# Spilled rows of a graph attention kernel: the third spill block of a tile shared with the tile in front

## The diff under test

A tile has two blocks of its own (OWN = 2) and two chained ones: block 2 of tile t is the same gather as block 3 of tile t - 1. Where tile t - 1 overflows its block 2, the rest goes to the head of the next tile's block 2, and the base of each tile says how much of its block 2 the tile in front has taken. So the first half gathers 14 + 2 + 1 blocks for each tile, and one more behind the last tile. The chained gather is issued fifth of a tile's, behind the indices of its spill blocks; the dot products of the spilled rows of tile t - 1 wait for the chained gathers of tile t - 1 and tile t. The number of blocks in the maps stays four. In the second half the chained rows go through a ring of four buffers. In VectorE's step the spill map stands ahead of the sort and the spill probabilities behind the lists; the columns found from the codes are made a step earlier, behind the spill indices and ahead of the spilled dot products; on TensorE the maps come ahead of the weighted sum.

```diff
--- before.py
+++ after.py
@@ -37,10 +37,12 @@
 SLOTS = 40
 SPILL = SLOTS - PRIMARY
 PART = PRIMARY // 2
-OWN = 3
-BLOCKS = OWN + 1
-GATHERS = PRIMARY + BLOCKS
-SHARE = 8
+OWN = 2
+BLOCKS = OWN + 2
+GATHERS = PRIMARY + OWN + 1
+CHAIN = GATHERS - 1
+CHAIN_AT = 4
+RING = 4
 KEEP = 8
 EXTRA = 8
 FOLD = 8
...
@@ -169,8 +170,8 @@
         masked_row = adj_sb[:, 0, :].bitcast(F32)
         key_row = adj_sb[:, 1, :].bitcast(F32)
         bad = key_row[:, 0:4 * TILES].rearrange("p (k t) -> p k t", t=TILES)
-        shared_keys = weighed[:, 0:3, :].rearrange("p a d -> p (a d)")[:, 0:2 * ROW].rearrange("p (g r) -> p g r", g=2)
-        shared_weighed = weighed[:, 4:6, :]
+        ring_keys = weighed[:, 0:5, :].rearrange("p a d -> p (a d)")[:, 0:RING * ROW].rearrange("p (g r) -> p g r", g=RING)
+        chain_weighed = weighed[:, 5:9, :].rearrange("p (b c) d -> p b c d", b=2)
         blocks = weighed[:, 0:4, :]
         turned_sb = weighed[:, 4:8, :]
         acc = weighed[:, 8, :]
...
@@ -458,7 +459,7 @@
                 sp.wait_ge(adj_in[b], half * 32 + (16 if b else 0))
                 if not isinstance(t, int) or t >= 4:
                     sp.sem_inc(settled, 1)
-                    sp.wait_ge(spill_gathered[b], half * (16 * BLOCKS) - 16 * BLOCKS)
+                    sp.wait_ge(spill_gathered[b], half * (16 * OWN) - 16 * OWN)
                 sp.sem_inc(settled, 1)
                 sp.dma_start(adj_sb[:, b, N // 2:N], adj[bass.ds(t * P, P), N // 2:N]).then_inc(adj_in[b], 16)
 
@@ -522,6 +523,14 @@
             nc.gpsimd.iota(row_iota[:, :], [[P, BLOCKS]], base=0, channel_multiplier=1,
                            allow_small_or_imprecise_dtypes=True).then_inc(iotas, 1)
 
+            def chain(t, b, idx):
+                pool.wait_ge(spill_idx_ready, min(t + 1, TILES))
+                pool.sem_inc(settled, 1)
+                pool.indirect_dma_start(
+                    out=keys[:, b, CHAIN, 0:D], out_offset=None, in_=ks,
+                    in_offset=bass.IndirectOffsetOnAxis(ap=idx, axis=0)
+                ).then_inc(chain_in[b], 16)
+
             def gather(t, half, b):
                 pool.wait_ge(idx_ready, t + 1)
                 if t >= 2:
@@ -529,16 +538,18 @@
                     pool.wait_ge(part_weighed, t - 1)
                 pool.sem_inc(settled, 1)
                 for s in range(PRIMARY):
-                    if s == PART and t >= 2:
-                        pool.wait_ge(weighted, t - 1)
-                        pool.sem_inc(settled, 1)
+                    if s == CHAIN_AT and t >= 1:
+                        if t >= 2:
+                            pool.wait_ge(weighted, t - 1)
+                            pool.sem_inc(settled, 1)
+                        chain(t, b, idx_all[:, t, CHAIN:CHAIN + 1])
                     pool.indirect_dma_start(
                         out=keys[:, b, s, 0:D], out_offset=None, in_=ks,
                         in_offset=bass.IndirectOffsetOnAxis(ap=idx_all[:, t, s:s + 1], axis=0)
                     ).then_inc(early_gathered[b] if s < EARLY else late_gathered[b], 16)
-                pool.wait_ge(spill_idx_ready, t + 1)
-                pool.sem_inc(settled, 1)
-                for s in range(PRIMARY, GATHERS):
+                if t == 0:
+                    chain(t, b, idx_all[:, t, CHAIN:CHAIN + 1])
+                for s in range(PRIMARY, PRIMARY + OWN):
                     pool.indirect_dma_start(
                         out=keys[:, b, s, 0:D], out_offset=None, in_=ks,
                         in_offset=bass.IndirectOffsetOnAxis(ap=idx_all[:, t, s:s + 1], axis=0)
@@ -546,23 +557,29 @@
 
             for t in range(TILES):
                 gather(t, t // 2, t % 2)
+            pool.wait_ge(weighted, TILES - 1)
+            pool.sem_inc(settled, 1)
+            chain(TILES, 0, idx_last[:, :])
 
             with pool.If(sparse(pool) == 0):
 
                 for b in range(2):
                     pool.wait_ge(stored[b], 16 * (TILES // 2))
                 pool.wait_ge(y_ready, TILES)
+
+                def ring(t, idx):
+                    pool.indirect_dma_start(
+                        out=ring_keys[:, t % RING, :], out_offset=None, in_=wh_dram,
+                        in_offset=bass.IndirectOffsetOnAxis(ap=idx, axis=0)
+                    ).then_inc(ring_in[t % RING], 16)
 
                 def gather2(t, half, b):
                     if t >= 2:
                         pool.wait_ge(T["y_ready"], t - 1)
                     pool.sem_inc(settled, 1)
-                    if t % SHARE == 0:
-                        g = t // SHARE
-                        pool.indirect_dma_start(
-                            out=shared_keys[:, g % 2, :], out_offset=None, in_=wh_dram,
-                            in_offset=bass.IndirectOffsetOnAxis(ap=shared_idx[:, g:g + 1], axis=0)
-                        ).then_inc(shared_in[g % 2], 16)
+                    if t == 0:
+                        ring(0, idx_all[:, 0, CHAIN:CHAIN + 1])
+                    ring(t + 1, idx_all[:, t + 1, CHAIN:CHAIN + 1] if t < TILES - 1 else idx_last[:, :])
                     for s in range(PRIMARY, PRIMARY + OWN):
                         pool.indirect_dma_start(
                             out=keys[:, b, s, :], out_offset=None, in_=wh_dram,
...
@@ -652,7 +668,8 @@
                         done.then_inc(part_weighed, 1)
                 act.wait_ge(pf_done, t + 1)
                 for c in range(BLOCKS):
-                    last = act.activation(weighed[:, PRIMARY + c, :], keys[:, b, PRIMARY + c, 0:D], ACT.Copy,
+                    rows = keys[:, b, PRIMARY + c, 0:D] if c <= OWN else keys[:, 1 - b, CHAIN, 0:D]
+                    last = act.activation(weighed[:, PRIMARY + c, :], rows, ACT.Copy,
                                           scale=prob_spill[:, b, c, 0:1])
                 last.then_inc(weighted, 1)
 
@@ -802,7 +819,6 @@
 
             def sort_codes(t, half, b, prev=None):
 
-                candidates(t, half, b)
                 dve.wait_ge(cand_done, t + 1)
                 dve.sem_inc(settled, 1)
                 if prev is None:
@@ -826,8 +842,9 @@
                                              ALU.mult, ALU.add))
                 mark(nc.vector.tensor_scalar(code_pos[:, :], code_int[:, :], POS - 1, None, ALU.bitwise_and))
 
-            def lists(t, half, b, prev=None, last=None):
-
+            def found_cols(b):
+
+                dve.wait_ge(dve_chain, count[0])
                 mark(nc.vector.max(multi[:, :], rest[:, :]))
 
                 link(nc.vector.scalar_tensor_tensor(top_col[:, :], top_base[:, :], float(N + (FOLD - 1) * POS),
@@ -845,11 +862,10 @@
                 link(nc.vector.scalar_tensor_tensor(
                     grid_found[:, :], grid_bits[:, :, :].rearrange("p k s -> p (k s)"), 0.0,
                     grid_cols[:, :, :].rearrange("p k s -> p (k s)"), ALU.is_gt, ALU.mult))
-                mark(nc.vector.max(found[:, SLOTS - KEEP:SLOTS - KEEP + EXTRA], grid_found[:, :]))
-                written = count[0]
-                if last is not None:
-                    spill_prob(*last)
-                dve.wait_ge(dve_chain, written)
+                link(nc.vector.max(found[:, SLOTS - KEEP:SLOTS - KEEP + EXTRA], grid_found[:, :]))
+
+            def lists(t, half, b, prev=None):
+
                 if prev is None:
                     largest(cols[:, b, KEEP:SLOTS], found[:, :])
                 else:
@@ -870,12 +886,13 @@
                 mark(nc.vector.tensor_copy(end_all[:, t, 0:2], ps_end[:, 0:2]))
                 link(nc.vector.tensor_scalar(end_all[:, t, 2:4], ps_end[:, 0:2], float(OWN * P), base_all[:, t:t + 1],
                                              ALU.max, ALU.add))
-                mark(nc.vector.tensor_tensor(shift[:, b, OWN:BLOCKS], row_iota[:, OWN:BLOCKS], base_all[:, t:t + 1],
-                                             ALU.subtract))
-                if (t + 1) % SHARE:
-                    link(nc.vector.tensor_scalar(over[:, :], ps_end[:, 2:3], float(OWN * P), float(-OWN * P), ALU.max,
-                                                 ALU.add))
-                    mark(nc.vector.tensor_tensor(base_all[:, t + 1:t + 2], base_all[:, t:t + 1], over[:, :], ALU.add))
+                mark(nc.vector.tensor_scalar(shift[:, b, OWN:BLOCKS], row_iota[:, OWN:BLOCKS], base_all[:, t:t + 1],
+                                             None, ALU.subtract))
+                if t < TILES - 1:
+                    link(nc.vector.tensor_scalar(over[:, :], ps_end[:, 2:3], float(OWN * P), base_all[:, t:t + 1],
+                                                 ALU.max, ALU.add))
+                    mark(nc.vector.tensor_scalar(base_all[:, t + 1:t + 2], over[:, :], float(OWN * P + P),
+                                                 float(-OWN * P - P), ALU.max, ALU.add))
                 make_map(t, b).then_inc(map_ready, 1)
 
             def make_map(t, b):
@@ -910,12 +927,18 @@
                 for c in range(BLOCKS):
```

(145 more changed lines are left out.)

1 line of the change is left out of this document (removed).

## The program it belongs to

```python
# layer 0
scores = leaky_relu(einsum('nd,md->nm', x, ks), 0.2)
attn   = softmax(where(adj > 0, scores, -9e15), axis=1)
x      = layernorm(x + einsum('nm,md->nd', attn, ks))
# layer 1
Wh = (x @ W).reshape(N, H, D)                    # N = 8192, H = 4, D = 32
e  = leaky_relu(s_src[:, None, :] + s_dst[None, :, :], 0.2)
attention = softmax(where(adj[:, :, None] > 0, e, -9e15), axis=1)
x  = layernorm(x + elu(einsum('ijh,jhd->ihd', attention, Wh).reshape(N, H * D)))
```

## Baseline

| | |
|---|---|
| median of 3 runs | 2927.58 us (2927.14 to 2929.17) |
| the profiled execution's own time | 2915.26 us |
| its span | 2913.5 us |
| GpSimd (POOL) busy | 2150.2 us, 74% |
| VectorE (DVE) busy | 1838.6 us, 63% |
| TensorE (PE) busy | 1735.0 us, 60% |
| ScalarE (ACT) busy | 1044.3 us, 36% |
| mean granted TensorE clock | 0.737 |

### One profiled run, no edit

How to read it: one execution, slowest core, us unless ns; L and a number is a source line. 1 busy time by engine, 2 the same in 40 slices (tenths; PEclk the granted TensorE clock), 3 DMA queues, 4 the chain that set the end, 5 groups by cost and what they waited for, 6 DMA issues and landing times.

```text
span 2913.5 us, 40084 instructions
## 1 busy us (share of the span) xinstructions
PE 1735.0 (60%) x10050; PEld 1503.0 (52%) x10050; DVE 1838.6 (63%) x10720; ACT 1044.3 (36%) x2247; POOL 2150.2 (74%) x2257
## 2 busy tenths in 40 slices
PE   4777777777777777777753454444444444444444
PEld 2666656666566565666643443444444444444444
DVE  5887777777777777878734544545545445445454
ACT  4666666666666666666520000000000000000000
POOL 4777777777777777777747777777777777777775
PEclk7878888888878888788766666666666666666666
DMA  8766776677666776667312222222222222222222
GB/s 302 278 231 242 255 255 231 230 251 257 245 231 235 254 254 239 230 241 258 109 37 56 58 56 57 58 56 58 57 56 58 56 57 57 56 57 58 56 57 46
DMA packets 118720, 432.21 MB, mean 148 GB/s; under 512 B 41152, under 2 KB 65984, under 8 KB 101952
## 3 DMA queue, kind: packets, MB, share of 16 engines
q1 hardware_dynamic: 46656, 281.37, 24.9%
q0 software_dynamic: 71936, 149.71, 21.3%
HBM read 422.40 MB, written 8.52 MB: 148 GB/s over the span
## 4 chain that ended last, share of the span: by engine, by line
POOL 41%; issue 21%; DVE 15%; PE 11%; DMA 11%; ACT 1%; SPq 0%; DVEq 0%; POOLq 0%; ACTq 0%
POOL keys L572 22%; POOL keys L535 10%; DMA keys<-in_L_gnn_ks_dram,idx_all 8%; POOL keys L567 5%; POOL keys L542 4%; PE ps_y L1437 3%; DVE prod L939 3%; PE ps_y L1329 3%; DMA keys<-wh_rows,idx_all 2%; DMA adj_sb<-in_adj_dram 1%; DVE keys L1136 1%; PE ps_xs L1309 1%; DVE cols L795 1%; PE ps_spill L1296 1%; DVE found L797 1%
## 5 line engine op out<-in xcount | busy, mean ns | idle before, releaser
L535 POOL DMA_INDIRECT keys<-in_L_gnn_ks_dram,idx_all x896 | 855.8, 955 | 306.7 <-issue 258.7
L572 POOL DMA_INDIRECT keys<-wh_rows,idx_all x896 | 857.6, 957 | 273.0 <-issue 267.6
L1437 PE MATMUL ps_y<-keys,ident 128*128 128x128 f32 x1764 | 351.6, 389 | 323.7 <-DVE weighed L1165 323.7
L1437 PEld LDWEIGHTS ps_y<-keys,ident 128*128 128x128 f32 x1764 | 339.4, 300 | 339.5 <-DVE weighed L1165 175.7
L591 ACT ACTIVATE hit<-adj_sb 128x8192 bf16<-128x8192 int32 x63 | 442.3, 7021 | 26.8 <-DMA adj_sb<-in_adj_dram 26.8
L1414 PE MATMUL ps_score<-prob,to_spill 128*128 128x104 f32 x512 | 130.3, 435 | 436.1 <-ACT prob L698 436.1
L1116 DVE TENSOR_TENSOR e<-keys,src_all 128x56 f32<-128x56 f32 x64 | 16.0, 250 | 573.7 <-DMA keys<-wh_rows,idx_all 573.7
L1414 PEld LDWEIGHTS ps_score<-prob,to_spill 128*128 128x128 f32 x512 | 114.1, 328 | 447.1 <-ACT prob L698 447.1
L694 ACT ACTIVATE to_row<-ps_toT 128x512 f32<-128x512 f32 x64 | 38.2, 597 | 750.5 <-PE ps_toT L1316 750.5
L542 POOL DMA_INDIRECT keys<-in_L_gnn_ks_dram,idx_all x256 | 242.8, 949 | 78.0 <-issue 65.8
L1329 PEld LDWEIGHTS ps_y<-weighed,ident 128*128 128x128 f32 x1764 | 292.7, 263 | 3.3 <-ACT weighed L655 3.2
(11 more groups left out here) (174 smaller groups left out, 3666.0 us busy)
## 6 DMA issues: line engine op xcount, KB each, us to landing
adj_sb<-in_adj_dram SPq DMA_DIRECT2D x126, 2048.0 KB
keys<-in_L_gnn_ks_dram,idx_all POOLq DMA_INDIRECT x1152
keys<-wh_rows,idx_all POOLq DMA_INDIRECT x1088, 2.6
wh_rows<-wh_sb SPq DMA_DIRECT2D x64, 66.0 KB
adj_sb<-in_adj_dram SPq DMA_DIRECT2D x4, 1024.0 KB, 9.0
x_sb<-in_x_dram SPq DMA_DIRECT2D x64, 64.0 KB
out_dram<-x SPq DMA_DIRECT2D x64, 64.0 KB, 1.7
weighed<-in_L_gnn_a_dram SPq DMA_DIRECT2D x1, 128.0 KB, 4.3
```

What stands on the lines that cost most here:

```text
L535: pool.indirect_dma_start(out=keys[:, b, s, 0:D], out_offset=None, in_=ks, in_offset=bass.IndirectOffsetOnAxis(ap=idx_all[:, t, s:s + 1], ...
L572: pool.indirect_dma_start(out=keys[:, b, s, :], out_offset=None, in_=wh_dram, in_offset=bass.IndirectOffsetOnAxis(ap=idx_all[:, t, s:s + 1 ...
L1437: mm(ps_y[:, 0:D], ident[:, :], keys[:, b, s, 0:D], start=(s == 0), stop=False)
```

## A guess before measuring

VectorE's turn, lengthened to 23.2 us by waiting for the chained row, was to replace GpSimd's 22.5 us as the bound: 0.7 x 63 = 44 us, less 9 in the second half, +35, about 2960 us, range 2855 to 3020.

## Measured

New time over old: 1.049, so slower.

The changed kernel takes 3069.37 us (3068.07 to 3071.43) against 2927.36 us, a ratio of 1.049 (1.047 to 1.050): 142 us slower. The forecast was slower, at 2960 us, and the range ended at 3020.

The account below looks back on a forecast made before the run.

Parts of the forecast that it names:

- a gather is worth 1.25 us: First half, GpSimd: each gather costs 0.95 us busy plus 0.30 of issue; one fewer per tile is worth 79 us.
- the new loop: First half, VectorE: the chained row is gathered after its tile's spill indices and used in the same turn; adds 44 us.
- the turn of 23.2 us: First half: VectorE's predicted time per tile, 21.0 us plus a wait of 2.2, against 22.5 us before.
- The terms of the loop: VectorE's turn: 14.1 us from lists to spill indices, 6.9 to the next lists, plus 2.2 waiting for the chained row.
- the landing of every chained gather: First half: reckoned at 5.6 us, as the fifth gather falls inside the adjacency load; 4.0 outside, 7.0 inside.
- 0.3 was put down: First half: issue time of the chained gather, 0.3 us, added to its 5.6 us landing.
- 6.9 - 3.7 = 3.2: VectorE: 6.9 us of work from spill indices to next lists, 3.7 of it ahead of the spill dot products.
- way to the other side: First half: chained row lands in about 4 us, VectorE's turn stays 21.3 us, time ends at 2844 us; faster given 0.35.
- The second half: Second half of the kernel: 1096 gathers become 1089, worth 9 us.

## Afterwards

### Why the direction was right and the size wrong

**The main cause.** The changed kernel is 142 us slower because in the first half VectorE's turn (its work from one tile to the next) now holds two places that wait for gathers issued in the same turn, next to the adjacency load. One is the chained row of the next tile, ahead of the spilled dot products (107.9 us in all). The other is the early rows (the first seven gathers of a tile), used at the lists (113.1 us); the last three of them stand behind the chained gather in GpSimd's order. A gather behind the start of a load lands after 6.6 us in the median; with next to no load it takes 2.8. Where the chained gather falls into the load, its own row is late; where it goes out ahead of the load, the early rows behind it fall in. The lists waited for rows before too (124.9 us), but GpSimd's 22.5 us set the turn then; now GpSimd itself stands idle for 190.3 us ahead of the chained gather. The turn grew from 22.65 to 25.10 us. In the profiled executions, which are 153 us apart, 63 x 2.45 = 154 us is the difference of the first halves.

With nearly all of the adjacency load left out and the dependencies kept, the kernel took 0.973 of the time before, with a turn of 21.59 us. With the load kept and both waits taken away (the chained gather issued eighth, and the tile's own chained row read in place of the next one's) it took 0.971, with 21.46 us. With the wait for the next tile's row alone taken away it took 1.018, and with the early rows alone set free (the chained gather issued eighth) 1.033.

Between the changed kernel and the one with both waits taken away lie 63 x 3.64 = 229 us. VectorE's two waits for rows are 180 us of it (221.0 against 40.7), and its waits for TensorE about 55 (160.5 against 106.0 at the three places where the sum of the scores, the attended rows and the spill probabilities are read).

**That GpSimd sets the pace and a gather is worth 1.25 us: right.** The prediction put 17 x 1.25 = 21.25 us on GpSimd's turn if nothing else binds. With both waits gone the turn was 21.46 us and the kernel 2.9% faster than before: the saving is there, and it is lost to waits.

**That the new loop turns the gain into a loss: right, and half of the story.** The prediction named the chained row as gathered and used in one VectorE turn. VectorE did wait for it, 107.9 us in all. The changed order of steps without the chained gather cost nothing (0.998).

**The early rows: the step that failed.** The prediction summed one loop, from the spill indices over the chained row to the next lists, and set the turn by it at 23.2 us. It left out that the fifth place of the chained gather also moves the early rows behind it. The seventh early row is issued three places, 3.75 us, behind the chained one, and that one only after the spill indices. So the lists waited for rows for 113.1 us in the changed kernel, 1.8 us a turn; 25.10 - 1.8 = 23.3 us is an estimate of the turn without that wait, close to the 23.2 of the prediction. With the wait for the chained row alone taken away the lists waited 175.7 us, and the turn stayed at 23.60 us, 0.95 longer than before: the turn of 23.2 us was out of reach even without the loop that the prediction had described. The estimate was not tested by itself. The run with the chained gather issued eighth, in which the early rows are on time, had a turn of 24.45 us, but it also issues the chained row later, and waits longer for it (182.6 us).

**The terms of the loop: by the estimate above right in sum, in part by luck.** The prediction reckoned 5.6 us for the landing of every chained gather. There were two kinds: 6.6 us in the median for those behind the start of a load, and at most 3.0 us for one in the timeline that went out 2 us ahead of it. The mean of the two, 4.8 us, is under the 5.6. Other terms were too small: the gather started 0.98 us after the start of the instruction that writes the indices, 0.8 us after its end, where 0.3 was put down; and from the spilled dot products to the lists VectorE took 4.27 us in one turn of the timeline, 1.74 of them a wait for TensorE, and 3.33 in the next one without its wait for rows, where 6.9 - 3.7 = 3.2 were put down. The prediction's way to the other side had the chained row landing early and the gain kept. Every second turn was such a turn, and the time was lost there at the lists.

The Trainium skill (DMA: Bandwidth & Descriptors, section Queues, rings and completion order) says that each DMA engine takes turns between the queues that have work for it, a packet at a time. By that a small gather would have to let packets of the load go in between. The runs agree with it as far as they go (6.6 us behind the start of a load, 2.8 without it); the turns themselves are in no row here.

**TensorE behind the wait: not reckoned.** The score sums wait for VectorE's late dot products, and VectorE then waits for them (77.1 us in all). Most of that comes with the new order of steps and costs nothing there: with the order alone changed the same place waited 57.3 us. Behind a long wait TensorE is slower too. In the timeline of the changed kernel:

```profile
914.41 1.91 PE L1306 MATMUL ps_score<-spread,to_row 128*128 128x26 f32 x8 [2.81 <-DVE spread L984]
...
916.14 3.59 PE L1263 MATMUL ps_code<-hit,scaled_id 128*128 128x512 bf16 x8
```

In that of the kernel before:

```profile
905.07 1.89 PE L1238 MATMUL ps_code<-hit,scaled_id 128*128 128x512 bf16 x8
```

The granted clock of stretches of the changed kernel (the value ahead of the DMA share):

```profile
911.00:914.00 3.00, 0.60 (x3) 0.10 (x1) 0.87 (x8) 0.00 (x0) 2.09 (x4) 1.00 0.64 245
...
917.00:921.00 4.00, 4.00 (x13) 1.99 (x11) 2.92 (x30) 0.62 (x3) 3.08 (x4) 0.50 0.21 54
```

After 2.8 us of idle time TensorE came to 0.50, which is 1.2 GHz, and the eight packing matmuls (L1263, which turn adjacency into codes) ahead of the probabilities took 3.59 us. In the kernel before they took 1.89 us, at 1.00 (2.4 GHz) between 905 and 907 us. Over the kernel one of these matmuls took 447 ns in the mean, 385 before; 436 with the chained gather issued eighth, and 384 both with the wait for the next tile's row alone taken away and with both waits gone. So the slow matmuls come with the wait for the chained row. What they make of the 142 us was not measured by itself.

**The second half: missed, small.** Seven gathers less were to give 9 us. From the first chained or shared gather of the second half to the end of the span it took 1401.8 us before and 1399.1 after. The gathers of Wh had a mean of 963 ns in place of 957, which is 5 us on 896 of them, and the start of the half came 3.3 us later behind the last spill indices, so nothing is left.

### What to carry to other kernels

Taking an item off the engine that sets the pace pays only as far as the next loop allows; list every wait that the new order puts inside one turn, and for each producer that is moved also the items that stand behind it in the same queue. Where a transfer is used in the turn that issues it, price it by its landing time beside the heavy load (here 6.6 us), not by the quiet one (2.8 us), and ask which transfer meets the load when this one goes out ahead of it. When taking away one suspected wait gives little, take away both before a theory is dropped: here the two alone gave 3.1% and 1.6%, and together 7.8%.

### What the runs showed of the hardware

A gather of 128 rows of 512 bytes landed 2.8 us (2.8 to 3.0) after its start with next to no other traffic. Behind the start of a 2 MB half of an adjacency load it took 6.6 us in the median (up to 7.4); one that started 2.0 us ahead of the load was there within 3.0 us. Leaving out the other half of the load brought only 0.9 us between 300 and 800 us (6.1 after 7.0), as the gather still fell into the half that was left. In these runs it counted more whether a load ran at that moment than how much was loaded in a turn.
